# Three key plans instead of two, expert rows scattered by groups into regions, and a reordered self-attention step

## The diff under test

Cross-attention gets three plans: 384 keys for the first 8 sequences, 256 for the next 8, 128 for the last 16, in parts of 128 keys, each plan in a block of its own (xa, xm, xb). A loop without passes is left out of the program.

```diff
@@ -63,9 +64,10 @@
     for off in range(-lead, peel * per):
         step(Tick(0, off, per))
     last = items // per - 1
-    with eng.Fori(peel, last) as it:
-        for off in range(per):
-            step(Tick(it, off, per))
+    if last > peel:
+        with eng.Fori(peel, last) as it:
+            for off in range(per):
+                step(Tick(it, off, per))
     for off in range(per + drain):
         step(Tick(last, off, per))
...
-LATE_PLAN = KeyPlan(CTX - 420, 105, 4, 0, 2, 2, 0, NB // 2)
-LAST_PLAN = KeyPlan(CTX - 105, 105, 1, 0, 2, 2, NB // 2, NB // 2)
+FAR_PLAN = KeyPlan(CTX - 384, 128, 3, 0, 2, 2, 0, NB // 4)
+MIDDLE_PLAN = KeyPlan(CTX - 256, 128, 2, 0, 2, 2, NB // 4, NB // 4)
+LAST_PLAN = KeyPlan(CTX - 128, 128, 1, 0, 2, 2, NB // 2, NB // 2)
 WHOLE_PLAN = KeyPlan(0, 128, 11, 36, 1, 1, 0, NB)
...
-        cross_rows(nc, st, ins, "xa", wfold, ofold, gamma, beta, nanf, flag, (LATE_PLAN, WHOLE_PLAN))
+        cross_rows(nc, st, ins, "xa", wfold, ofold, gamma, beta, nanf, flag, (FAR_PLAN, WHOLE_PLAN))
+        cross_rows(nc, st, ins, "xm", wfold, ofold, gamma, beta, nanf, flag, (MIDDLE_PLAN, None))
         cross_rows(nc, st, ins, "xb", wfold, ofold, gamma, beta, nanf, flag, (LAST_PLAN, None))
 
```

```diff
-                c = t.back(-4)
+                c = t.back(-3)
                 if c.exists(NB):
                     n = c.index()
-                    at_least(pe, ln_done, n + 1)
-                    at_least(pe, xnT_ready, n)
-                    at_least(pe, proj_read, n - 1)
-                    pe.transpose(front[:, 0:S], xn[:, :], st.ident[0:S, 0:S]).then_inc(xT_ready, 1)
+                    at_least(pe, xnT_ready, n + 1)
+                    for j in range(nproj):
+                        ins = pe.matmul(front[:, j * S:(j + 1) * S], wproj[:, j, :], xnT[c.phase(PER)][:, :],
+                                        start=True, stop=True)
+                    ins.then_inc(proj_ready, 1)
                 u = t.back(2)
                 if u.exists(NB):
                     n = u.index()
                     at_least(pe, heads_done, n + 1)
                     pe.matmul(back[0:S, 0:D], headsT[:, :], wo[:, :], start=True, stop=True).then_inc(y_ready, 1)
-                c = t.back(-3)
-                if c.exists(NB):
-                    n = c.index()
-                    at_least(pe, xnT_ready, n + 2 if t.back(-4).exists(NB) else n + 1)
-                    for j in range(nproj):
-                        ins = pe.matmul(front[:, j * S:(j + 1) * S], wproj[:, j, :], xnT[c.phase(PER)][:, :],
-                                        start=True, stop=True)
-                    ins.then_inc(proj_ready, 1)
...
                         .then_inc(v_ready, 1)
+                c = t.back(-4)
+                if c.exists(NB):
+                    n = c.index()
+                    at_least(pe, ln_done, n + 1)
+                    at_least(pe, xnT_ready, n)
+                    at_least(pe, proj_read, n)
+                    pe.transpose(front[:, 0:S], xn[:, :], st.ident[0:S, 0:S]).then_inc(xT_ready, 1)
...
             def step(t):
-                c = t.back(-4)
-                if c.exists(NB):
-                    n = c.index()
-                    at_least(act, xT_ready, n + 1)
-                    at_least(act, v_ready, n - 3)
-                    act.activation(xnT[c.phase(PER)][:, :], front[:, 0:S], ACT.Copy).then_inc(xnT_ready, 1)
                 c = t.back(-3)
...
+                c = t.back(-4)
+                if c.exists(NB):
+                    n = c.index()
+                    at_least(act, xT_ready, n + 1)
+                    at_least(act, v_ready, n - 3)
+                    act.activation(xnT[c.phase(PER)][:, :], front[:, 0:S], ACT.Copy).then_inc(xnT_ready, 1)
```

```diff
-                    sync.dma_start(w1[:, :].rearrange("p (e f) -> p e f", e=E)[:, half, :],
-                                   ins["L0_ffn_W1"][half].rearrange("e d f -> d e f")).then_inc(w_in, 16)
+                    sync.dma_start(w1[:, half, 0:F], ins["L0_ffn_W1"][half].rearrange("e d f -> d e f")).then_inc(w_in, 16)
                     sync.dma_start(w2[:, half, :, :], ins["L0_ffn_W2"][half].rearrange("e (j p) o -> p e j o", p=D))\
                         .then_inc(w_in, 16)
-                for dst, name in ((b1row, "L0_ffn_b1"), (b2row, "L0_ffn_b2")):
-                    sync.dma_start(dst[:, :], ins[name].rearrange("(a e) f -> a (e f)", a=1)
-                                   .broadcast_to([TILE, dst.shape[1]])).then_inc(w_in, 16)
+                sync.dma_start(b2row[:, :], ins["L0_ffn_b2"].rearrange("(a e) f -> a (e f)", a=1)
+                               .broadcast_to([TILE, E * D])).then_inc(w_in, 16)
+                with nc.allow_non_contiguous_dma(reason="4096 single elements, once"):
+                    for e in range(E):
+                        sync.dma_start(w1[:, e, F:WB], ins["L0_ffn_b1"][e].rearrange("(f p) -> p f", p=D)).then_inc(w_in, 16)
+                sync.wait_ge(spare_set, 1)
+                sync.dma_start(routed[E * REGION:E * REGION + IDLE * TILE].rearrange("(j p) d -> p j d", p=TILE),
+                               spare_rows[:, E:E + IDLE, :]).then_inc(filled, 16)
+                sync.wait_ge(tails_ready, 1)
+                for e in range(E):
+                    at = sync.value_load(tail_row[0:1, e:e + 1], min_val=0, max_val=E * REGION - TILE)
+                    sync.dma_start(routed[bass.ds(at, TILE)], spare_rows[:, e, :]).then_inc(filled, 16)
...
-                run_steps(pool, step, 0, NB, 0, 4, 1)
-                pool.wait_ge(kept, NB)
-                pool.wait_ge(zeroed, 16)
-                pool.wait_ge(rows_ready, 1)
-
                 for n in range(NB):
+                    if n % GS == 0:
+                        pool.wait_ge(rows_ready, n // GS + 1)
                     pool.indirect_dma_start(routed, bass.IndirectOffsetOnAxis(ap=row[:, n:n + 1], axis=0),
...
+                def normalise(g):
+                    for n in range(g * GS, (g + 1) * GS):
+                        dve.tensor_scalar(xn[:, n, 0:D], st.xs[:, n, :], st.mean[:, n:n + 1], st.rstd[:, n:n + 1],
+                                          ALU.subtract, ALU.mult).then_inc(ln_done, 1)
...
+                def rank(g):
+                    now = slice(g * GS, (g + 1) * GS)
+                    dve.wait_ge(counted, g + 1)
+                    for i in range(GS):
+                        n = g * GS + i
+                        link(dve.tensor_tensor(upto[:, n + 1, :], upto[:, n, :],
+                                               counts[g % 2][0:S, (GS + i) * E:(GS + i + 1) * E], ALU.add))
+                    dve.tensor_tensor(place[:, now, :], upto[:, now, :],
+                                      counts[g % 2][0:S, 0:GS * E].rearrange("p (n e) -> p n e", n=GS), ALU.add)\
+                        .then_inc(counts_read, 1)
+                    dve.wait_ge(counts_read, g + 1)
+                    link(dve.tensor_tensor(place[:, now, :], place[:, now, :], pick[:, now, :], ALU.mult))
+                    link(dve.tensor_reduce(rowf[:, now], place[:, now, :], AX.X, ALU.add))
+                    dve.tensor_copy(row[:, now], rowf[:, now]).then_inc(rows_ready, 1)
+
+                normalise(0)
+                for g in range(NB // GS):
+                    if g + 1 < NB // GS:
+                        normalise(g + 1)
+                    choose(g)
+                    rank(g)
+
```

```diff
+            for k in range(TILES):
+                if k >= PER and k % G == 0:
+                    sync.wait_ge(home_ready, k // G - 1)
+                at = sync.value_load(tile_row[0:1, k:k + 1], min_val=0, max_val=E * REGION + (IDLE - 1) * TILE)
+                sync.dma_start(xin[k // G % 2][:, k % G, :], routed[bass.ds(at, TILE)]).then_inc(x_loaded[k % PER], 16)
...
-                    at_least(pe, h_read, k - 1)
-                    pe.matmul(hbank[s][:, :], xT[s][:, :], w1[:, bass.ds(e * F, F)], start=True, stop=True)\
-                        .then_inc(h_ready, 1)
-                u = t.back(3)
-                if u.exists(TILES):
-                    k, s = u.index(), u.phase(2)
-                    at_least(pe, gelu_done, k + 1)
-                    at_least(pe, hT_read, k - 1)
+                    at_least(pe, w1_ready, k + 1)
+                    at_least(pe, gelu_done, k - 1)
                     for f in range(FQ):
-                        i = pe.transpose(hTbank[s][:, f * TILE:(f + 1) * TILE], hidden[s][:, f * D:(f + 1) * D], st.ident[:, :])
-                    i.then_inc(hT_ready, 1)
-                u = t.back(4)
+                        i = pe.matmul(hbank[s][:, f * TILE:(f + 1) * TILE], w1now[u.phase(4)][:, f * D:(f + 1) * D],
+                                      xT[s][:, :], start=True, stop=True)
+                    i.then_inc(h_ready, 1)
+                u = t.back(2)
                 if u.exists(TILES):
                     k, s = u.index(), u.phase(2)
                     e = expert_of(pe, u)
```

(142 more changed lines are left out.)

167 lines of the change are left out of this document (54 added, 113 removed).

## What the kernel has to compute

```python
x = x + _L0_attn_ref(_layernorm(x), ...)                 # 16 heads of 8 channels, rotary
x = x + _L0_xattn_ref(_layernorm(x), ctx_1024, mask, ...)  # 8 heads of 64, keys of 1444 context rows
x = x + _L0_ffn_ref(_layernorm(x), ...)                  # 8 experts, each token to the best one
x = x + _L1_attn_ref(_layernorm(x), ...)                 # 16 heads, causal
x = x + _L1_xattn_ref(...); x = x + _L1_ffn_ref(...)
# _L0_xattn_ref: only keys with a true mask count
sim = jnp.where(media_mask[:, None, None, :], sim, neg_inf)
# mask_BxS2_bk0 is true on the last 0 to 361 context rows of a sequence (a length drawn for each)
# _L0_ffn_ref, for each expert ei
h = gelu(xf @ W1[ei] + b1[ei], approximate=False)        # 128 -> 512
y = h @ W2[ei] + b2[ei]                                  # 512 -> 128
out = out + y * (gf * mask)[:, None]
```

## Where the time went without the edit

| | |
|---|---|
| median of 3 runs | 1693.82 us |
| profiled execution: own time, span | 1694.5 us, 1692.9 us |
| mean granted TensorE clock | 0.892 |
| busy PE, DVE, ACT, POOL | 1386.2, 971.1, 661.6, 392.9 us |
| DMA moved | 53.16 MB, mean 31 GB/s |

### Its profile

The page is one execution under the profiler, slowest core; times in us unless marked ns, Lnnn a source line. Parts: engine busy times, 40 slices in busy tenths (PEclk is TensorE's granted clock), DMA queues, the critical chain, the costliest instruction groups (busy, mean ns, idle before and its releaser), DMA issues. The chain is left out here.

```text
span 1692.9 us, 40732 instructions
## 1 busy us (share of the span) xinstructions
PE 1386.2 (82%) x13158; PEld 1029.3 (61%) x13159; DVE 971.1 (57%) x3134; ACT 661.6 (39%) x1754; POOL 392.9 (23%) x649
## 2 busy tenths in 40 slices
PE   0799994999999979997239749999959999998453
PEld 0466653788888868886216525555537777775222
DVE  4577773555555535656414455555546666665876
ACT  0233331655566536664114313333324444442053
POOL 1455540000000005553443312222200000000022
PEclk9999996999999979997559959999979999998555
DMA  2000001000000000003311100000022222220001
GB/s 59 1 2 0 0 1 42 15 13 14 20 12 13 2 8 8 7 7 102 131 41 51 61 18 2 0 0 0 1 78 71 88 80 77 87 88 1 14 0 39
DMA packets 38433, 53.16 MB, mean 31 GB/s; under 512 B 10952, under 2 KB 28596, under 8 KB 38060
## 3 DMA queue, kind: packets, MB, share of 16 engines
q1 hardware_dynamic: 32834, 45.51, 8.7%
q0 software_dynamic: 3456, 5.20, 1.0%
q10 hardware_dynamic: 2026, 1.02, 0.2%
HBM read 44.20 MB, written 7.50 MB: 31 GB/s over the span
## 5 line engine op out<-in xcount | busy, mean ns | idle before, releaser
L846 DVE CUSTOM_DVE_ANT_0 xa_probs<-xa_psum,xa_mask_add 100x420 f32<-100x420 f32 x128 | 76.2, 595 | 143.5 <-PE xa_psum L747 134.2
L500 POOL TENSOR_TENSOR a_split<-a_qk,all_headmask 128x400 f32<-128x400 f32 x128 | 107.5, 860 | 188.0 <-ACT a_qk L354 185.5
L771 PE MATMUL xa_psum<-xa_probsT,xa_rows 105*128 105x100 f32 x1024 | 135.2, 275 | 0.0
L771 PEld LDWEIGHTS xa_psum<-xa_probsT,xa_rows 105*128 105x128 f32 x1024 | 124.6, 192 | 0.0
L361 ACT ACTIVATE a_probsT<-a_psum 100x800 f32<-100x800 f32 x64 | 53.6, 837 | 167.8 <-PE a_psum L297 167.8
L747 PE MATMUL xa_psum<-xa_ctxT,xa_qT 128*100 128x420 f32 x256 | 112.9, 524 | 0.0
L1457 PE MATMUL cp_h_bank<-cp_probsT,cp_rows 128*128 128x100 f32 (+1 forms) x768 | 106.9, 278 | 0.0
L1488 ACT ACTIVATE cp_probs<-cp_sbank,cp_low 100x512 f32<-100x512 f32 (+1 forms) x96 | 62.9, 656 | 107.0 <-DVE cp_low L1567 107.0
L1438 PE MATMUL cp_sbank<-cp_ctxT,cp_qT 128*100 128x512 f32 (+1 forms) x192 | 97.1, 588 | 1.3 <-ACT cp_probs L1488 1.1
L1457 PEld LDWEIGHTS cp_h_bank<-cp_probsT,cp_rows 128*128 128x128 f32 (+1 forms) x768 | 95.6, 191 | 3.2
L817 ACT ACTIVATE xa_probsT<-xa_psum 105x400 f32<-105x400 f32 x128 | 64.3, 503 | 80.8 <-PE xa_psum L759 80.8
(11 more groups left out here) (402 smaller groups left out, 3458.0 us busy)
## 6 DMA issues: line engine op xcount, KB each, us to landing
cp_rows<-in_ctx SPq DMA_DIRECT2D x32, 704.0 KB
xa_rows<-in_ctx SPq DMA_DIRECT2D x16, 210.0 KB
routed<-er_spare_rows SPq DMA_DIRECT2D x1, 2064.0 KB, 7.5
ex_xin<-routed SPq DMA_DIRECT2D x8, 258.0 KB
ex_w<-in_L_ffn_W SPq DMA_DIRECT2D x2, 1024.0 KB
ex_b1row<-in_L_ffn_b SPq DMA_DIRECT2D x1, 2048.0 KB
ex_back<-answers SPq DMA_DIRECT2D x4, 400.0 KB
xb_rows<-in_ctx SPq DMA_DIRECT2D x16, 52.5 KB
```

Of the source, the lines that this page charges most:

```text
L500: ins = pool.tensor_tensor(split[slot][:, w, :, :], q[:, w:w + 1, :].broadcast_to([D, HG, S]), st.headmask[:, :].rearrange("p (g a) -> p g ...
L771: i = pe.matmul(out_bank(plan, h // 4)[:, (h % 4) * S:(h % 4 + 1) * S], rows_in[slot4][0:size, c, :], probsT[u.phase(2)][0:size, c, :], st ...
L846: dve.tensor_tensor_reduce(probs[s4][:, 0:plan.keys], score_bank(plan, t)[0:S, 0:plan.keys], mask_add[t.phase(2 * H) // H][:, 0:plan.keys] ...
```

## On the chip

The edit saved 7.4% of the run time.

The changed kernel takes 1570.59 us, median of 4 runs (1563.45 to 1571.02), against 1694.55 us before: a ratio of 0.926, 95% interval 0.9235 to 0.9285, 124 us less. The profiled execution took 1570.9 us, its span is 1569.4 us.

The account below looks back on a forecast made before the run. The prediction took the kernel as a row of blocks, each on the path, with TensorE pacing xa. Savings of 60 + 24 + 16 + 5 = 105 us, some 7 us taken back, gave 1596 us, range 1562 to 1634.

Parts of the forecast that it names:

- The rate of 1.62 ns a column: Block xa, TensorE without a pause: a head streams 1513 columns in 2.46 us, 1.62 ns a column.
- Cross-attention 60 us less: Blocks of key plans: 128 heads at 315 us become 64 at 2.07 and 64 at 1.51 us; 60 us less.
- one more block boundary: Between cross-attention blocks: drain, loads and a slow restart at a clock of 0.63, estimated to cost 18 us.
- The 4 us for 128 keys: Block xb, 1.17 us a head where its columns need 0.91: 128 keys cost only about 4 us.
- 4 us set aside: Cross-attention heads of 384 and 256 keys: 4 us added to 229 us for less slack on other engines.
- Scatter 16 us sooner: Expert routing: scattering while later groups are still routed starts the scatter about 16 us sooner.
- Expert tiles 24 us less, a tile from 2.6 to 1.85 us: Expert tiles: without four transposes 1152 of 1664 columns remain; a tile taken at 1.85 us, 24 us less.
- The floor by GpSimd's indirect DMA, 1.75 us a tile: Expert tiles: 56 us for 32 indirect DMAs by the scatter, taken as a floor of 1.75 us a tile.
- Self-attention 5 us less, by covering a wait for the heads of 14.7 us in both layers: Self-attention: projections cover the 14.7 us wait for the heads; VectorE nearly as full, so 5 us counted.
- Unrolled code and single-element loads take back 7 us: Changed kernel: unrolled code and the bias columns' single-element loads may take back some 7 us.
- All sequences through 1444 keys: Cross-attention: ninth sequence reaches beyond 256 keys, all take 1444 keys, near 2950 us; chance of slower 0.05.

## Afterwards

### Why the prediction was right

The time, 1570.6 us, lies in the range from 1562 to 1634 us, 25 us below the 1596 us forecast as likeliest: the main mechanisms were right, several sizes were off, and in the second self-attention the wait that the forecast counted on wasn't there.

**The main cause is cross-attention with shorter, better cut key plans**: put alone into the kernel before, the three plans gave 1622.5 instead of 1694.3 us, 72 of the 124 us. TensorE works there without a pause, and a head costs about the columns that it streams. Keeping 384 keys but cutting them in four parts of 96 instead of three of 128 cost 37.2 us in those blocks: each part brings a transpose and a product of 100 columns a head. Going from 420 to 384 keys at four parts is worth 11.5 us, the third plan 26.5 us, and 128 instead of 105 keys for the short half cost 4.3 us. The rate of 1.62 ns a column taken from the trace held: counting the TensorE instructions that start between first and last scores, it was 1.64 ns at 420 keys (186,416 columns in 304.9 us), 1.63 at 384 and 1.69 at 256 keys. The Trainium skill, "FP8 and Floating Point Precision", section "TensorE Precision Notes", has true FP32 take 4 passes through the array, which at 2.4 GHz is an estimated 1.67 ns a column; the trace agrees to within some 3%.

Point by point, forecast against measured:

- *Cross-attention 60 us less* (82 by shorter heads, less 18 for one more block boundary and 4 for the short half): 70.9 us. The mis-sized term is the boundary: it cost about 9 us, as the kernel without the middle plan shows (26.5 us lost, where the columns alone are worth an estimated 36). The slow clock and the short loads are there (57 matmul instructions in 20 us at a clock of 0.66), but most of what stands between two blocks is work that only changes its place. The 4 us for 128 keys were right (4.3). The 82 us hold 4 us set aside because a shorter head has less slack on the other engines; at most 2 of them are seen, since 86 us had been forecast without them and 75.2 and 9 us make 84, and TensorE stayed without a pause.
- *Scatter 16 us sooner*: routing ends 27.4 us sooner. With the first scatter held back until all groups were ranked, 19.0 us were lost again, so the early start was under-sized by 3 us, and 8.4 us come from a shorter routing that the forecast had left out: the spare rows shrank from 2.1 to 1.0 MB and their memset from 3.5 to 1.7 us, and the GpSimd copies and the one rank sum over all sequences went out. Which of them brings how much wasn't tried.
- *Expert tiles 24 us less, a tile from 2.6 to 1.85 us*: 22.5 us. The step fell from 2.50 to 1.92 us (first and last transpose, 31 steps), which is 18 us; the shorter pipeline brings 4.6 us at its end (17.7 to 13.1 us from the last transpose to the first addition), which the forecast hadn't counted, so that the near hit is in part luck. The columns did fall from 1664 to 1152 a tile, but one cost 1.67 ns instead of 1.50; one matmul of 512 columns had become four of 128, and whether that is why wasn't tried, nor were the tiles changed alone. The floor by GpSimd's indirect DMA, 1.75 us a tile, was a misreading: of the 24.6 us of idle time in it, 15.1 stood once, before the first scatter. In the scatter 31 intervals took 40.4 us, 1.30 us each, and in the tiles GpSimd spent 39.0 us waiting for VectorE's results.
- *Self-attention 5 us less, by covering a wait for the heads of 14.7 us in both layers*: 2.4 us in the profiled runs. This step failed for the second layer. Of the 14.7 us, 10.7 lie in the first self-attention, 0.25 us in most steps; the 4.0 us in the second are waits in its last three steps alone, which the new order leaves as they are. In the first, the projections do cover the wait: it is gone from the steady steps, a step fell from 6.21 to 6.01 us (over 21 steps), and the block by 11.3 us, 6 of them by its steps; the rest lies at the block's two ends. The traces of the other kernels repeat it: 288.6 us with the old order, 279.3 to 280.6 us in four with the new. In the second the order costs 2.6 us, shown by putting the old order back there: its step went from 7.33 to 7.25 us. There VectorE's maximum of the scores ends the same stretch in either order. The matmul that takes the heads, in one steady step of the first and one of the second self-attention of the kernel before (start in us, duration, engine, line; in brackets the wait):

```profile
120.11 0.46 PE L274 MATMUL a_psum<-a_wo,a_headsT 128*100 128x128 f32 x2 [0.25 <-DVE a_headsT L434]
...
1104.80 0.38 PE L274 MATMUL a_psum<-a_wo,a_headsT 128*100 128x128 f32 x2
```

- *Unrolled code and single-element loads take back 7 us*: no run shows such a cost. The first tile came 7.4 us after the last scatter, 7.6 before, so the bias columns were there in time.
- *All sequences through 1444 keys*: didn't happen; the block of 256 keys ran, so the ninth sequence fits in it.

So of the 25 us, 11 are cross-attention, 11 routing, 7 the cost that didn't come, less about 4 that tiles and attention fell short.

### What to carry to other kernels

Where TensorE never pauses, count streamed columns, not keys or bytes: cutting the same 384 keys in three parts of 128 instead of four of 96 was worth three times as much here (37.2 us) as the 36 keys that fell away (11.5 us). Price a new block boundary by the work it adds, not by the gap seen between blocks. And before a wait is removed by reordering, look in which layers it stands and at which wait ends the same stretch: the same new order gained 0.20 us a step in one attention and lost 0.08 in the other, where VectorE's maximum stood right behind the removed wait.

### What was unexpected of the hardware

TensorE's clock stayed at its low level (granted 0.50, 1.2 GHz) long into a busy block, and for different times. These stretches of 10 us are from the start of the second self-attention, before, in the changed kernel, and with the old order put back there (first line names the columns):

```profile
core 0: us, PE busy (x) PEld busy (x) DVE busy (x) ACT busy (x) POOL busy (x), PEclk, DMA share, GB/s
1005.00:1015.00 10.00, 9.24 (x43) 4.53 (x43) 2.91 (x5) 3.00 (x8) 4.15 (x6) 0.56 0.01 2
1015.00:1025.00 10.00, 8.78 (x119) 4.82 (x118) 4.54 (x8) 4.04 (x9) 2.08 (x3) 1.00 0.01 2
```

```profile
883.00:893.00 10.00, 9.43 (x41) 4.18 (x40) 2.57 (x5) 2.24 (x7) 2.07 (x3) 0.50 0.00 1
893.00:903.00 10.00, 9.57 (x174) 6.38 (x174) 5.06 (x10) 4.02 (x10) 2.07 (x3) 0.92 0.01 2
```

```profile
883.00:893.00 10.00, 9.09 (x40) 4.13 (x40) 2.72 (x4) 2.59 (x6) 1.60 (x2) 0.50 0.01 2
893.00:903.00 10.00, 9.88 (x121) 5.18 (x117) 4.04 (x8) 2.86 (x7) 2.51 (x5) 0.86 0.01 2
```

The block's memsets on VectorE begin at 988.6, 856.5 and 857.4 us. Before, the clock is up some 25 us into the block; in the other two only after some 38 us, though TensorE was busy for over 9 of every 10 us from 873 us on. In the kernel whose scatter waits for all ranks, with the new order too, it was up after some 27 us, and the second self-attention took 298.4 instead of 304.7 us. The kernel with the changed plans alone (old order) was up after some 25 us and took 296.1 us, the one without the middle plan (new order) after some 38 us and took 302.0 us. So this isn't the order's doing, and its size, some 12 us at half the clock, fits the 6 us that the order doesn't explain; what decides the moment stays open.

A weight load's time doesn't just rise with its columns. In the transposes of the probabilities (100 rows each) it took 172 ns for 105 columns (before), 141 ns for 128 (changed) and 126 ns for 96 (the kernel with four parts of 96 keys):

```profile
L759 PEld LDWEIGHTS xa_psum<-all_ident,xa_probs 100*105 100x105 f32 x512 | 67.2, 172 | 46.2 <-issue 34.4 <-DVE xa_probs L863 11.8
```

```profile
L764 PEld LDWEIGHTS xa_psum<-all_ident,xa_probs 100*128 100x128 f32 x192 | 23.6, 141 | 20.6 <-issue 19.4 <-DVE xa_probs L868 1.2
```

```profile
L761 PEld LDWEIGHTS xa_psum<-all_ident,xa_probs 100*96 100x96 f32 x512 | 54.3, 126 | 44.2 <-issue 34.3 <-DVE xa_probs L865 9.9
```

The Trainium skill, "TensorE: Matmul & The Clock Gate", section "LDWEIGHTS (loading the stationary operand)", has the time proportional to the columns; 105 columns contradict that here. The loads overlap with matmuls, so little of it may reach the end; a kernel that differs in this alone wasn't run.
